# Compressed probabilities padded to 72 rows on TensorE, and softmax normalisation on VectorE alone

### What does this kernel compute?

```python
# B=1, S=2048, NH=16, HD=128, R=16, C=S//R=128, WIN=128
w = softmax((hidden_states @ Wc + bc).reshape(B, C, R), axis=-1)
entries = einsum('bcr,bcrh->bch', w, hidden_states.reshape(B, C, R, HID))
ck = apply_rope(rmsnorm(entries @ Wk + bk, kn_w), block_ends)
cv = entries @ Wv + bv
cs = einsum('bhsd,bcd->bhsc', q, ck) * scale
cs = where(block_ends[None, :] <= pos[:, None], cs, -1000000000.0)
sink_s = einsum('bhsd,hd->bhs', q, sink_k) * scale
attn = softmax(concatenate([cs, sink_s[..., None]], axis=-1), axis=-1)
ctx_c = einsum('bhsc,bcd->bhsd', attn[..., :C], cv) + attn[..., C:] * sink_v[None, :, None, :]
ls = einsum('bhsd,bhtd->bhst', q, lk) * scale        # window: 0 <= s - t <= WIN
lattn = softmax(where(lmask, ls, -1000000000.0), axis=-1)
ctx_l = einsum('bhst,bhtd->bhsd', lattn, lv)
merged = 0.5 * (ctx_c + ctx_l)
out = merged.transpose(0, 2, 1, 3).reshape(B, S, NH * HD) @ Wo + bo
```

### What was edited?

Where the compressed probabilities are turned, copied, split and used, at least 72 rows are taken (`KC`) instead of `width(u)`. On tile 0 of each group VectorE sets the columns above the width to zero up to that count. VectorE multiplies the local probabilities by their inverse sums, behind the compressed ones; GpSimd's `normalise` is gone.

```diff
+KC = P // 2 + P // R
...
+            def rows_of(u):
+
+                return max(width(u), KC)
...
                         for c in parts:
-                            lo, n = (LC, width(u)) if c == 2 else (c * P, P)
+                            lo, n = (LC, rows_of(u)) if c == 2 else (c * P, P)
...
-                        n = width(u)
+                        n = rows_of(u)
                         ent = [probT_ent[0:n, part, :, :].rearrange("p h t -> p (h t)") for part in range(2)]
...
-                            n = width(u) if c == 2 else P
+                            n = rows_of(u) if c == 2 else P
...
                     def inverses(u):
                         dve.wait_ge(s["exps_done"], u + 1)
+                        if tile_of(u) == 0:
+                            v.memset(prob[:, :, LC + width(u):LC + KC], 0.0)
                         v.reciprocal(inv[:], sums[:]).then_inc(s["inv_ready"], 1)
                         dve.wait_ge(s["inv_ready"], u + 1)
                         at = slice(LC, LC + width(u))
                         v.tensor_tensor(prob[:, :, at], prob[:, :, at], bc(inv[:, 1, :], 2, width(u)), ALU.mult).then_inc(s["ent_prob"], 1)
+                        at = slice(0, 2 * P)
+                        v.tensor_tensor(prob[:, :, at], prob[:, :, at], bc(inv[:, 0, :], 2, 2 * P), ALU.mult).then_inc(s["prob_ready"], 1)
...
                         dve.wait_ge(s["p_ready"], 3 * u + 1)
-                        n = width(u)
+                        n = rows_of(u)
...
-                    def normalise(u):
-                        pool.wait_ge(s["inv_ready"], u + 1)
-                        at = slice(0, 2 * P)
-                        g.tensor_tensor(prob[:, :, at], prob[:, :, at], bc(inv[:, 0, :], 2, 2 * P), ALU.mult).then_inc(s["prob_ready"], 1)
...
-                        if prev:
-                            normalise(u - 1)
...
-                    normalise(NU - 1)
```

### Where does the old version spend its time?

One profiled execution on the slowest core, in us unless ns is written; L12 is line 12 of the kernel. 1 busy time (PEld: TensorE's weight loads), 2 busy tenths in 40 slices (PEclk: granted clock), 3 DMA queues, 4 the chain that ended last, 5 costly groups with the idle time before them and its releaser, 6 DMA issues. The chain is left out here.

```text
span 1362.0 us, 24286 instructions
## 1 busy us (share of the span) xinstructions
PE 1217.3 (89%) x7526; PEld 1032.1 (76%) x7526; DVE 1024.4 (75%) x2451; ACT 849.3 (62%) x3068; POOL 614.7 (45%) x435
## 2 busy tenths in 40 slices
PE   4469999999999999999999999997789967899990
PEld 2258888888888888888888888886467856799890
DVE  5857878888788888878888777884986537876663
ACT  1337888887888888788888777884323324444440
POOL 4524434444443444434344343442107746866661
PEclk7779999999999999999999999998699988899995
DMA  7134101111110111111100000000105455677768
GB/s 228 32 137 149 37 26 37 28 35 29 34 38 26 37 28 35 33 29 38 28 15 3 1 1 1 1 0 8 71 1 180 155 176 146 122 120 120 114 108 262
DMA packets 79454, 90.96 MB, mean 67 GB/s; under 512 B 14177, under 2 KB 73826, under 8 KB 78946
## 3 DMA queue, kind: packets, MB, share of 16 engines
q1 hardware_dynamic: 61650, 66.64, 16.1%
q0 software_dynamic: 14448, 19.31, 8.5%
q10 hardware_dynamic: 3232, 3.46, 0.8%
HBM read 65.89 MB, written 40.66 MB: 78 GB/s over the span
## 5 line engine op out<-in xcount | busy, mean ns | idle before, releaser
L1033 POOL TENSOR_TENSOR prob<-prob,inv 128x1024 f32<-128x1024 f32 x64 | 137.9, 2154 | 287.2 <-DVE inv L900 287.2
L789 ACT ACTIVATE prob<-psum,nmx,rstd_q 128x256 f32<-128x256 f32 (+16 forms) x512 | 242.5, 513 | 0.0
L651 PE MATMUL psum<-w_split,h_now 128*128 128x512 f32 x384 | 159.4, 415 | 8.3 <-DVE h_now L955 7.7
L1037 POOL TENSOR_TENSOR rstd<-ms_eps,half_const 128x4 f32<-128x4 f32 x64 | 88.5, 1383 | 163.3 <-DVE ms_eps L868 163.3
L1514 POOL DMA_INDIRECT acc<-y_out,xs_t x79 | 122.7, 1553 | 73.9 <-DVE y_out L1749 68.0
L769 ACT ACTIVATE squares<-qk_tok 128x128 f32<-128x128 f32 x512 | 152.1, 304 | 5.0 <-DVE qk_tok L861 4.3
L652 PE MATMUL psum<-w_split,h_now 128*128 128x512 f32 x384 | 153.5, 400 | 0.0
L653 PE MATMUL psum<-w_split,h_now 128*128 128x512 f32 x384 | 153.2, 399 | 0.0
L702 PEld LDWEIGHTS psum<-probT,v_ring 128*128 128x128 f32 x1024 | 120.3, 193 | 18.3 <-ACT probT L804 18.1
L702 PE MATMUL psum<-probT,v_ring 128*128 128x128 f32 x1024 | 130.2, 281 | 0.0
L789 ACT ACTIVATION_READ_ACCUMULATOR prob<-psum,nmx,rstd_q 128x1 f32 x512 | 117.9, 230 | 0.0
(11 more groups left out here) (278 smaller groups left out, 3689.0 us busy)
## 6 DMA issues: line engine op xcount, KB each, us to landing
xs<-in_pads SPq DMA_DIRECT2D x45, 273.0 KB, 3.3
xs_t<-xs SPq DMA_DIRECT2D x79, 136.5 KB, 2.7
x_acc<-in_w_ex SPq DMA_DIRECT2D x9, 608.0 KB, 4.0
w_stage<-in_w_groups SPq DMA_DIRECT2D x48, 96.0 KB, 1.9
acc<-in_pads SPq DMA_DIRECT2D x2, 2176.0 KB, 13.7
stage<-in_w_ex SPq DMA_DIRECT2D x7, 608.0 KB, 4.8
sh_raw<-in_w_sh SPq DMA_DIRECT2D x1, 2304.0 KB, 9.3
x_acc<-in_x SPq DMA_DIRECT2D x2, 1024.0 KB, 14.6
```

Of the source, the lines that this page charges most:

```text
L651: t.matmul(out, lhs[1], rhs[0], start=start, stop=False)
L789: ins = a.activation(prob[:, h, lo:hi], psum[:, SC_BANK + h, lo:hi], ACT.Exp, bias=nmx[:, c, h:h + 1], scale=rstd_q[:, h:h + 1], accum_out ...
L1033: g.tensor_tensor(prob[:, :, at], prob[:, :, at], bc(inv[:, 0, :], 2, 2 * P), ALU.mult).then_inc(s["prob_ready"], 1)
L1037: g.tensor_tensor(rstd[:, 0, :], ms_eps[:, 0, :], half_const[:, 0:HG], ALU.pow).then_inc(s["rstd_ready"], 1)
```

### How long did it take before?

| | |
|---|---|
| median of 3 runs | 1360.64 us (1355.6 to 1361.33) |
| the profiled execution's own time; its span | 1363.89 us; 1362.0 us |
| busy over the span: PE / PEld / DVE / ACT / POOL | 89% / 76% / 75% / 62% / 45% |
| 540 to 650 us, in the attention loop: PE busy, DVE busy, ACT busy, POOL busy | 110.00, 88.53, 90.72, 43.88 us |
| granted TensorE clock in that stretch | 1.00 |
| line 1033, POOL normalises 128x1024 | 64 times, mean 2154 ns, 137.9 us |

### What was expected?

The prediction took TensorE, without a pause in the attention loop, as the bound, with the rotation chain having slack only on narrow tiles. Terms +8, -4 and -3 us gave net +1 us: 1362 us, range 1348 to 1375.

### What happened to the run time?

New time over old: 1.0123, so slower.

The changed kernel takes 1374.8 us (median of 4 runs, 1370.93 to 1376.04) against 1358.12 us of the kernel before, measured beside it: ratio 1.0123, 95% interval 1.0078 to 1.0169. It is slower by about 17 us. That is inside the range of the prediction by 0.2 us only; the sum behind it had given +1 us, and a time longer by over 0.5% had been given the smallest of the three chances, 0.29.

What follows compares the result with a forecast made beforehand.

Steps and rivals of the forecast that it cites:

- The net delay of the chain: VectorE's chain to the rotation: multiply 1.2 us, part regained from the subtract; net about 0.6 us later in 48 steps with weights.
- That the chain has slack only on narrow tiles, and that the padding's gain is nearly eaten there: Rotation chain: 0.6 us slack on narrow tiles, TensorE already waits 0.27 us on wide ones; padding's gain nearly eaten.
- The term for the wide steps with weights: 24 wide steps with weights at +0.35 us each, giving +8 us; ScalarE may hide some 0.15 us.
- The narrow steps with weights: 24 narrow steps with weights at -0.15 us each, giving -4 us, the padding's gain nearly eaten.
- The last 16 steps: Last 16 steps, without the weight subtract: the eight narrow ones keep 0.4 us each, giving -3 us.
- Where the padding's gain comes from: 32 narrow steps: 0.25 us in weighting matmuls, as much around it in transposes; up to 0.5 us each, at most 16.
- The strongest way to the other side: Chain has more slack than the wide step shows; padding's gain stays in all 32 narrow steps, giving 1347 us.

### Why was the prediction right in its place and too low in its sum?

The forecast was 1362 us. It added up to +1 us: +8 for the wide tiles (8 to 15) in steps with a weight subtract, -4 for the narrow ones there (0 to 7), -3 for the last 16 steps, which have none. Measured were +16.7 us. The place of the cost was right and its size was not; that 1374.8 us lie within a range up to 1375 is luck, not support for the sum.

**The main cause.** The change put a 1.22 us multiply at the head of VectorE's chain (reciprocal, normalising, bias, rotation) that ends in GpSimd's scaling and TensorE's turning of the next keys and queries. That chain closes on itself through ScalarE's copies and exponentials, and on the 31 timed steps of the wide tiles (8 to 15) it had next to no slack (TensorE turned 0.05 us after the scaling ended, 0.12 to 0.19 us in the steps without weights): they became 0.57 us longer each on average, 17.6 us in all, and the whole kernel 16.7 us. Work of the same length, put at the same place without the change, did the same: with the padding and GpSimd's normalising kept, a VectorE reduction of 1.22 us, its result unused, ahead of the bias took the kernel from 1340.0 to 1379.2 us (the loop from 811.5 to 846.8 us, in the changed kernel 848.0), and 1.37 us of such reductions late in VectorE's step left it at 1341.6 us. It is the place, not VectorE's load.

**The net delay of the chain (forecast 0.6 us): right.** The multiply took 1.22 us (estimated 1.2), and the weight subtract fell from 920 to 346 ns (estimated 350). In a wide step with weights the scaled rotation ends 8.07 us behind the reciprocal instead of 7.51. The reading of a 192-element operation that takes 920 ns as a wait for the other engine held. By the Trainium skill's "SBUF — State Buffer", section "SBUF: two separate sides", a GpSimd instruction that reads SBUF and a VectorE instruction with two SBUF inputs lock a shared port pair for their whole length, and the one that comes second is blocked. The traces agree: the weight subtract (two SBUF inputs) waited until GpSimd's multiply was done, the bias (one input in PSUM) took 1216 ns with GpSimd's multiply beside it and 1217 ns without.

**That the chain has slack only on narrow tiles, and that the padding's gain is nearly eaten there: right.** With the padding alone the narrow steps with weights got 0.51 to 0.56 us shorter and the kernel took 1340.0 us, ratio 0.985; with VectorE's normalising alone it took 1374.0 us, ratio 1.012; with both 1374.8. The 19 us gain and the 15 us loss do not add up. With the padding alone the turning on a narrow tile already comes 0.05 us behind the scaling, 0.58 us before: the slack is spent. The later rotation then costs its 0.56 us on narrow tiles as on wide ones, and TensorE waits 62 times for the scaled rotation, some 0.34 us each, against 30 times without the padding.

**The term for the wide steps with weights, +0.35 us each: mis-sized.** It measured 0.56 to 0.57. Two allowances in it were wrong. ScalarE was to hide 0.15 us; on tile 13 its copy of the keys began 0.69 to 0.70 us after the turning in either kernel and moved from 8.26 to 8.81 us behind the reciprocal, the whole delay. For the 0.1 us that are still missing from 0.6 the forecast named no reason. Slack on the less wide tiles is not one: tile 10 had as little as tile 13 (the scaling ended at 7.41 and the turning began at 7.46).

**The narrow steps with weights, -0.15 us each: mis-sized.** They measured 0.00 to +0.04 but for each group's first (-0.03 to -0.11), as the same 0.15 us of ScalarE's was not there.

**The last 16 steps: the step that failed.** They were taken to be free of the chain, because the weight subtract is gone there: nothing for the wide tiles, -0.4 us for each narrow one. But of the nine timed wide steps without the subtract six lost 0.56 to 0.63 us as well (4.7 us over the nine), and the narrow ones gained only about 0.12 (1.0 us). Before the change the scaling of a wide step there ended only 0.27 us earlier than in a step with weights (7.24 against 7.51 us), since the first rotation then waited for GpSimd in the subtract's place. Removing an instruction that mostly waits moves the wait to the next one. With TensorE's turning at 7.36 us, 0.12 us behind, there was no room for the 0.69 us by which the scaling moved.

**The zeros for tile 0: left out of the sum.** Setting the columns to zero takes 0.27 us ahead of the reciprocal and made the last step of each of the first three groups longer by 0.28 us, 0.8 us in all.

**Where the padding's gain comes from: half right.** The forecast had 0.25 us in the weighting matmuls and as much around it in the transposes. The 0.5 us were there, but not in the transposes of the narrow part: padding these alone gave 1358.9 us, ratio 1.000. They lie around the three matmuls that contract over the compressed rows. In the trace before, from tile 7 (64 rows) to tile 8 (72): from the eight local transposes to the first of the three 0.96 to 0.79 us, from the second to the sixteen weighting matmuls 0.32 to 0.24, from these to the third 1.98 to 1.73. Together 0.50 us, at the passages between a contraction over at most 64 rows and one over 128; the matmuls themselves are alike (0.50 and 0.48 us), and so are ScalarE's copy and VectorE's split of these rows. With the padding alone the same gaps shrink alike on the same tile (tile 6: 0.97 to 0.79, 0.32 to 0.23, 1.98 to 1.75 us). A fourth passage, from the third matmul to the turning, shows only where the turning does not wait for the chain, in the last 16 steps: 0.43 us with 64 rows or fewer, 0.32 with 72. There the narrow steps got 0.63 to 0.86 us shorter with the padding alone, 0.71 on average; the 0.5 us of the others are as much as the chain let through. That the matmuls are the cause is by difference: padding them alone was not run. The Trainium skill's "TensorEngine Tiling (Array Packing)", section "Key Properties", says that a change of tiling mode drains TensorE, and its section "Available Configurations" lists modes with tiles of 64 rows. The gaps agree with that, but no trace here shows the mode.

**The strongest way to the other side** in the prediction, that the chain had more slack and 1347 us would come out, did not happen; a kernel with the padding alone, GpSimd still normalising, reaches 1340.0 us, as it leaves the chain as it was.

What stays open is a test that shortens the chain of the changed kernel. Moving the weight split behind the rotation was meant to do it and took 1379.4 us; it took about 0.15 us off the start of the rotation, and added 0.19 us to GpSimd's scaling, with which the split now collides.

### What carries over to other kernels?

Before work moves from an idle engine to a busy one, ask where in the busy engine's order it lands: 1.22 us at the head of a chain that closes on itself cost 0.57 us a step, and more work than that at its end cost nothing. Where a chain delivers only some 0.05 us before the pacing engine takes the result, as here in the wide steps with weights, the chain is as tight as the engine, and a saving on the engine there is lost to the first thing that lengthens the chain; measure two halves of a change separately, since here one gained 19 us, and the other, put on top of it, cost 35.

### What did the runs show of the hardware?

A matmul that contracts over 64 rows takes as long as one over 72 (0.50 and 0.48 us), but the passages to and from its neighbours over 128 rows cost 0.50 us more per step (one passage to the first two matmuls, one back, one to the third), and 0.11 us more for the passage behind the third where nothing else holds it up. Zeros up to 72 rows were enough to be rid of it, and the kernel gained 19 us by the 32 narrow steps. Transposes with few output rows showed no such cost: padding them alone gave ratio 1.000. A GpSimd multiply of 1024 elements (2154 ns) held up the next VectorE instruction that reads two operands from SBUF by 0.57 us on average (920 against 346 ns), and in the other direction a 0.35 us VectorE subtract lengthened GpSimd's multiply of 512 elements from 1041 to 1166 ns on average.
